# Relative attention on one core: a new cyclic order of the steps of a unit

## The chip, the cores and the metric

The kernel runs on one core of a Trainium2 chip. The metric is the device time of one execution in microseconds; lower is better. The core has a matrix engine (PE in the profile; its weight loads are PEld), a vector engine (DVE), a scalar engine (ACT), GpSimd (POOL) and SyncE (SP). Each runs its own instruction stream in order, and they wait for each other on semaphores. Transfers are issued by SP and by ACT here and carried out by 16 DMA engines that all queues share.

## The reference

The program is a block of four layers, each with a layer norm and a residual: relative attention, a mixture of experts, windowed attention, a second mixture of experts. The change touches only the relative attention (8 sequences of 512 tokens, 256 channels, 16 heads of 16 channels, 63 distance buckets). Cut to what matters:

```
q, k, v  = heads of x @ w_qkv.T             # q scaled by hd ** -0.5
attn     = q @ k.T
attn    += take(q @ rpe_k_table, bucket)     # bias by query and distance
attn    += take(k*scale @ rpe_q_table, bucket).T   # bias by key and distance
attn     = softmax(attn)
out      = attn @ v + segment_sum(attn, bucket) @ rpe_v_table
x        = x + out @ w_proj.T + b_proj
```

`bucket` is the distance j - i clipped to -31..31. Outside a band of 63 diagonals both biases depend only on the side of the diagonal, so the kernel puts those into the matrix product and adds only the band.

## The kernel before

`relative_stage` works through 32 units: 8 sequences `b` times 4 groups `g` of 4 heads. A unit has 4 query tiles of 128 rows, and the steps of a unit are written out by hand as a cycle of four slots, one for each tile, in three lists: `RELATIVE_ORDER` for PE (line 1599), `RELATIVE_SCALAR_ORDER` for ACT (1606), `RELATIVE_VECTOR_ORDER` for DVE (1613). Each engine executes its list in order, unit after unit; the waits are derived from the lists, so that the order is all that is chosen. Some steps work ahead: `LEAD` (1586) says by how many units.

The steps, by the names in the lists:

- `scores` t: PE computes the scores of tile t into four PSUM banks (L2038). It waits until all four heads of the tile before were exponentiated. DVE adds the window of biases `win` to the band and takes the row maxima (`max`, L2358 and L2359, one step for two heads), and ACT exponentiates (`exp`, L2144, two heads a step) into `prob`.
- `probs_T` 4t+h: PE transposes one head of the probabilities of the tile before (L2005) into one of two PSUM banks that are used in turn, and ACT (L2120) or DVE (L2342) copies it out. `band`, `bins_T` and `out` go through the same two banks, in the order of the PE list.
- `values`, `lower` (L2047, L2054): the products with v of two tiles before; `lower` needs the mask that POOL computes (L2219).
- `q`, `k`, `v`, `g_low`, `g_up`, `g_pos`, `s_neg`, `s_pos`, `bins`: products into the single bank `ps_w`, each of which needs the one before to be copied out.

Two chains go through DRAM. The first is the bias by key: `g_pos` and `g_up` of a unit end in `gbias` (halves 1 and 0). SP writes each half out (`bias_out`, L1879) and reads it back skewed by four transfers (`bias_back`, L1892) into `shifted`. `s_pos` needs half 1 of `shifted`, `s_neg` half 0; DVE adds them to the products (L2327) in `summed`. The second is the band: PE transposes `summed` (`band`, L2012), ACT copies it (L2124), POOL adds two small sums for each half of the band (`sums`, after its mask in the third slot), SP writes it out by four transfers (`band_rows`, L1903) and reads it back skewed into `win` by four transfers, one a tile (`windows`, L1912), which the first maximum of tile t of the next unit waits for. The probabilities near the diagonal go the other way: ACT issues a transfer of `prob` to DRAM (`home`, L2152) and one that reads it back skewed into `bins` (`bins_home`, L2160), for `bins_T`.

SP's list for a unit u is, in order: load of the next sequence's x (`load_x`, where g is 1), `bias_out` of both halves for u+2, `band_rows` for u+1, `bias_back` of both halves for u+2, `windows` for u+1, and the `store` of the heads of u-1 (L1917).

Of the kernel before, what the change touches and what calls it, by code (L numbers as in the profile page):

```python
# [29 lines left out]
HG = 4  # L30
# [1152 lines left out]
def window_stage(nc, tag, const, x_d, xnT_d, wqT_d, wkT_d, wvT_d, woT_d, gamma_d, bias_d, y_d):  # L1183
# [402 lines left out]
LEAD = {"q": 3, "v": 2, "k": 2, "g_pos": 2, "g_low": 2, "g_up": 2, "s_neg": 1, "s_pos": 1, "band": 1, "bins_T": -1, "bins": -1, "out": -1}  # L1586
# [6 lines left out]
    ("q", 0, 0), ("k", 0, 0), ("g_low", 0, 0), ("g_up", 0, 0), ("g_pos", 0, 0),  # L1593
    ("q", 1, 0), ("k", 1, 0), ("v", 0, 0), ("s_neg", 0, 0), ("s_pos", 0, 0), ("band", 0, 0), ("band", 0, 1),
    ("g_low", 1, 0), ("g_up", 1, 0), ("g_pos", 1, 0), ("q", 2, 0),
# [4 lines left out]
    ("scores", 0), ("k", 0), ("probs_T", 0), ("probs_T", 1), ("values", 0), ("s_pos", 0), ("probs_T", 2), ("lower", 0), ("probs_T", 3),  # L1600
    ("scores", 1), ("g_pos", 0), ("probs_T", 4), ("probs_T", 5), ("values", 1), ("s_neg", 0), ("probs_T", 6), ("lower", 1), ("probs_T", 7), ("v", 0),
    ("scores", 2), ("g_low", 0), ("probs_T", 8), ("probs_T", 9), ("values", 2), ("g_up", 0), ("band", 0), ("band", 1), ("probs_T", 10), ("lower", 2), ("probs_T", 11),
    ("bins_T", 0), ("bins_T", 1),
    ("scores", 3), ("q", 0), ("probs_T", 12), ("probs_T", 13), ("values", 3), ("bins", 0), ("probs_T", 14), ("lower", 3), ("probs_T", 15), ("out", 0),
]
RELATIVE_SCALAR_ORDER = [
    ("k", 0), ("probs_T", 0), ("home", 0), ("exp", 0), ("probs_T", 1), ("exp", 1), ("probs_T", 2),
    ("g_pos", 0), ("probs_T", 4), ("home", 1), ("exp", 2), ("probs_T", 5), ("exp", 3), ("probs_T", 6),
    ("g_low", 0), ("probs_T", 8), ("home", 2), ("exp", 4), ("probs_T", 9), ("band", 0), ("exp", 5), ("band", 1), ("probs_T", 10),
    ("x", 0), ("bins_T", 0), ("bins_T", 1),  # L1610
    ("q", 0), ("probs_T", 12), ("home", 3), ("exp", 6), ("probs_T", 13), ("exp", 7), ("probs_T", 14),
]
RELATIVE_VECTOR_ORDER = [
    ("max", 0), ("max", 1), ("s_pos", 0), ("probs_T", 3),
    ("max", 2), ("max", 3), ("o", 0), ("s_neg", 0), ("probs_T", 7), ("v", 0),
    ("max", 4), ("max", 5), ("g_up", 0), ("probs_T", 11), ("x", 0),
    ("max", 6), ("max", 7), ("bins", 0), ("probs_T", 15), ("out", 0),
]


# [932 lines left out]
```

## Time and profile before

| | us |
|---|---|
| time, median of 3 runs | 4486.95 (4482.99 to 4490.35) |
| the profiled execution, its own time | 4464.51 |
| its span | 4462.7 |
| PE busy | 3704.4 (83%) |
| DVE busy | 2467.6 (55%) |
| ACT busy | 1833.0 (41%) |
| POOL busy | 784.6 (18%) |

The span holds the whole program, and the units of the relative attention lie between about 130 and 1390 us of it. In the rows below, the times of a timeline are microseconds from the start of the span. An engine with a q behind its name (SPq, ACTq) is that engine's issuing of transfers; the time beside it is the issuing alone, and the landing is a number of its own. A busy PE is not PE at its peak, so the idle times and who ended them are read first.

### The profile page before, as it was taken

How to read it: one execution, taken by the hardware profiler on the slowest of the kernel's cores; microseconds unless marked ns; L12 is line 12 of the kernel's file. 1: busy time of each engine (PE TensorE's matmuls, PEld its weight loads, DVE VectorE, ACT ScalarE, POOL GpSimd, SP SyncE). 2: the span in 40 equal slices, each digit the busy share in tenths (PEclk: the TensorE clock that was granted, in tenths of full speed). 3: DMA queues.
4: the chain of work that ended last, by engine and by line, in shares of the span. 5: the costliest groups of instructions: out<-in, count | busy, mean ns of one | idle time of the engine just before them, and what ended most of it. 6: DMA issues, size and time to landing. Idle time of an engine off the chain costs nothing. (4 is left out here: it accounts for less than half of the span.)

```text
span 4462.7 us, 91470 instructions
## 1 busy us (share of the span) xinstructions
PE 3704.4 (83%) x32904; PEld 2935.2 (66%) x32904; DVE 2467.6 (55%) x5021; ACT 1833.0 (41%) x3784; POOL 784.6 (18%) x714
## 2 busy tenths in 40 slices
PE   4788888888886694799994799999999786599998
PEld 3455555555554584688883577777777676588887
DVE  4455555555554468565554455555454566755554
ACT  1455555555553230344441344444444331144443
POOL 0112212221121000233321010100101000133332
PEclk9899999999998896899996999999999788699999
DMA  4445455544554420444433100000000231244442
GB/s 173 135 133 140 137 150 136 146 135 131 149 144 130 155 80 12 138 124 119 124 90 115 48 12 15 11 13 12 11 15 14 83 118 50 81 120 126 113 113 52
DMA packets 383892, 423.79 MB, mean 95 GB/s; under 512 B 172896, under 2 KB 323296, under 8 KB 370016
## 3 DMA queue, kind: packets, MB, share of 16 engines
q1 hardware_dynamic: 223840, 319.05, 22.1%
q10 hardware_dynamic: 135168, 67.13, 5.4%
q0 software_dynamic: 24576, 33.57, 4.5%
q8 instruction: 186, 3.05, 0.3%
q14 instruction: 122, 1.00, 0.1%
HBM read 269.37 MB, written 150.27 MB: 94 GB/s over the span
## 5 line engine op out<-in xcount | busy, mean ns | idle before, releaser
L2005 PEld LDWEIGHTS a_ps_p<-a_ident,a_prob 128*128 128x128 f32 x2048 | 238.8, 144 | 251.3 <-ACT a_probT L2120 111.8
L2005 PE MATMUL a_ps_p<-a_ident,a_prob 128*128 128x128 f32 x2048 | 306.2, 284 | 107.1 <-ACT a_probT L2120 85.8
L2144 ACT ACTIVATE a_prob<-a_ps_s,a_low 128x512 f32<-128x512 f32 x512 | 327.0, 696 | 161.4 <-DVE a_low L2359 106.1
L2219 POOL TENSOR_TENSOR a_below<-a_probT,a_upper 128x512 f32<-128x512 f32 x128 | 165.6, 1294 | 1003.2 <-DVE a_probT L2342 551.0
L2359 DVE TENSOR_REDUCE a_low<-a_ps_s 128x2 f32<-128x1024 f32 x256 | 313.5, 1225 | 8.8
L2358 DVE TENSOR_TENSOR a_ps_s<-a_ps_s,a_win 128x320 f32<-128x320 f32 (+1 forms) x256 | 135.1, 528 | 275.4 <-PE a_ps_s L2038 139.3
L1476 ACT ACTIVATE b_prob<-b_score,b_low 128x256 f32<-128x256 f32 (+1 forms) x512 | 240.7, 474 | 27.0 <-PE b_ps_p L1418 23.8
L2120 ACT COPY a_probT<-a_ps_p 128x512 f32<-128x512 f32 x384 | 228.9, 596 | 21.3 <-PE a_ps_p L2005 21.3
L1428 PEld LDWEIGHTS b_ps_o<-b_v,b_probT 128*128 128x128 f32 x1792 | 227.2, 191 | 9.9 <-issue 0.9
L1428 PE MATMUL b_ps_o<-b_v,b_probT 128*128 128x64 f32 x1792 | 228.2, 267 | 0.7 <-DVE b_o L1562 0.7
L1549 DVE CUSTOM_DVE_ANT_0 b_score<-b_ps_s,b_bias 128x256 f32<-128x256 f32 (+1 forms) x512 | 184.8, 389 | 59.5 <-PE b_ps_s L1409 40.0
L1556 DVE COPY b_probT<-b_ps_p 128x512 f32<-128x512 f32 (+1 forms) x256 | 155.8, 622 | 103.4 <-PE b_ps_p L1418 99.8
L662 DVE TENSOR_TENSOR ge_raw<-ge_gelu,ge_ps_u 128x512 f32<-128x512 f32 x128 | 88.1, 688 | 192.6 <-ACT ge_gelu L646 190.6
L662 DVE TENSOR_TENSOR fe_raw<-fe_gelu,fe_ps_u 128x512 f32<-128x512 f32 x128 | 88.1, 689 | 192.3 <-ACT fe_gelu L646 186.2
L646 ACT ACTIVATE ge_gelu<-ge_ps_g 128x512 f32<-128x512 f32 x128 | 76.6, 598 | 285.0 <-PE ge_ps_u L625 285.0
L646 ACT ACTIVATE fe_gelu<-fe_ps_g 128x512 f32<-128x512 f32 x128 | 76.6, 598 | 284.5 <-PE fe_ps_u L625 280.3
L1448 ACT ACTIVATE b_square<-b_ps_w 128x512 f32<-128x512 f32 x128 | 76.4, 597 | 281.4 <-PE b_ps_w L1369 281.4
L1492 POOL TENSOR_TENSOR b_rrms<-b_ms,b_minus_half 128x2 f32<-128x2 f32 x32 | 22.7, 708 | 938.3 <-DVE b_ms L1522 938.3
L1519 DVE TENSOR_TENSOR b_raw<-b_ps_w,b_gamma 128x512 f32<-128x512 f32 x128 | 88.6, 692 | 164.3 <-ACT b_square L1448 164.0
L278 PE MATMUL n_ps_xT<-n_ident,n_xn 128*128 128x128 f32 x256 | 62.9, 426 | 123.9 <-DVE n_xn L387 123.9
L2342 DVE COPY a_probT<-a_ps_p 128x512 f32<-128x512 f32 x128 | 88.3, 690 | 139.4 <-PE a_ps_p L2005 139.4
L997 POOL DMA_INDIRECT x<-fe_eo,fe_index_scatter x64 | 103.9, 1624 | 349.0 <-DVE fe_eo L1124 334.3
(400 smaller groups left out, 10645.7 us busy)
## 6 DMA issues: line engine op xcount, KB each, us to landing
a_win<-band SPq DMA_DIRECT2D x128, 384.0 KB, 5.5
prob<-a_prob ACTq DMA_DIRECT2D x128, 384.0 KB, 3.5
xnT<-n_xnT SPq DMA_DIRECT2D x32, 512.0 KB, 3.0
shift<-a_gbias SPq DMA_DIRECT2D x64, 256.0 KB, 2.1
a_shifted<-shift SPq DMA_DIRECT2D x256, 64.0 KB, 2.7
a_bins<-prob ACTq DMA_DIRECT2D x128, 128.0 KB, 3.8
fe_gT<-in_WgT SPq DMA_DIRECT2D x16, 1024.0 KB
fe_uT<-in_WuT SPq DMA_DIRECT2D x16, 1024.0 KB
```

Source lines behind the costliest of these rows:

```text
L646: nc.scalar.activation(gelu[:, slot % 2, :], ps_g[slot % 2][:, :], ACT.Gelu).then_inc(gelu_ready, 1)
L662: nc.vector.tensor_tensor(raw[:, slot % 2, :], gelu[:, slot % 2, :], ps_u[slot % 2][:, :], ALU.mult).then_inc(h_ready, 1)
L1428: mm = nc.tensor.matmul(ps_o[:, h % 8 * BD:(h % 8 + 1) * BD], probT[:, k % 2, r, c, :], v[:, t - 1 + c, h * BD:(h + 1) * BD], start=(c == ...
L1476: nc.scalar.activation(prob[:, hh, lo * P:], score[:, hh, lo * P:], ACT.Exp, bias=low[:, hh:hh + 1], scale=-1.0, accum_out=rsum[:, t % 2, ...
L1549: nc.vector.tensor_tensor_reduce(out=score[:, hh, lo * P:], in0=ps_s[k % 2][hh % 2][:, hh // 2, lo * P:], in1=bias[:, h, lo * P:], scale=- ...
L1556: nc.vector.tensor_copy(probT[:, k % 2, :, lo:, :], ps_p[k % 2][:, :, lo:, :]).then_inc(copied, 1)
L2005: last = nc.tensor.transpose(bank[:, c * P:(c + 1) * P], prob[:, t % 2, h, 32 + c * P:32 + (c + 1) * P], ident[:, :])
L2120: last = nc.scalar.copy(probT[:, t % 2, h, :], ps_p[i][:, :])
L2144: nc.scalar.activation(prob[:, t % 2, h, 32:32 + T], ps_s[pair][:, r, :], ACT.Exp, bias=low[:, h:h + 1]).then_inc(exped, 1)
L2219: nc.gpsimd.tensor_tensor(below[:, t % 2, :, :], probT[:, t % 2, :, t * P:(t + 1) * P], upper[:, :].unsqueeze(1).to_broadcast([P, HG, P]), ...
L2358: ch.link(nc.vector.tensor_tensor(both[:, :, c0:c1], both[:, :, c0:c1], win[:, g % 2, t, 2 * pair:2 * pair + 2, x0:x0 + c1 - c0], ALU.add))
L2359: nc.vector.reduce_max(low[:, 2 * pair:2 * pair + 2], both[:, :, :], AX.X, negate=True).then_inc(maxed, 1)
```

## The change

The three lists, the prologue and SP's list are written anew; the instructions are the same ones. On PE, `band` goes from the third slot to the start of the second, `s_neg` from the second slot to the end of the first, `bins_T`, `bins` and `out` one slot earlier, `g_low`, `g_up` and `k` into the last slot, and `k` now leads by three units where it led by two. On ACT each slot begins with the transfers of `home` (before, a copy of `probs_T` stood ahead of them), and two copies of `probs_T` stand ahead of the exponentials where there was one; one copy of the second slot goes from ACT to DVE. On SP, `bias_out` and `bias_back` are split in their halves, and the list of unit u is: `bias_back` of half 0 for u+1, `band_rows` for u+1, `bias_out` of half 1 for u+2, `windows` for u+1, `bias_back` of half 1 for u+2, `load_x` (where g is 0), `store`, `bias_out` of half 0 for u+2. POOL's list is not changed.

```diff
--- before.py
+++ after.py
@@ -1583,38 +1583,37 @@
-LEAD = {"q": 3, "v": 2, "k": 2, "g_pos": 2, "g_low": 2, "g_up": 2, "s_neg": 1, "s_pos": 1, "band": 1, "bins_T": -1, "bins": -1, "out": -1}
+LEAD = {"q": 3, "k": 3, "v": 2, "g_pos": 2, "g_low": 2, "g_up": 2, "s_pos": 1, "s_neg": 1, "band": 1, "bins_T": -1, "bins": -1, "out": -1}
 TURNED = ("probs_T", "band", "bins_T", "out")
 WHOLE = ("q", "v", "k", "g_pos", "g_low", "g_up", "s_neg", "s_pos", "bins")
 TABLES = ("g_pos", "g_low", "g_up", "s_neg", "s_pos")
 RELATIVE_PROLOGUE = [
-    ("q", 0, 0), ("k", 0, 0), ("g_low", 0, 0), ("g_up", 0, 0), ("g_pos", 0, 0),
-    ("q", 1, 0), ("k", 1, 0), ("v", 0, 0), ("s_neg", 0, 0), ("s_pos", 0, 0), ("band", 0, 0), ("band", 0, 1),
-    ("g_low", 1, 0), ("g_up", 1, 0), ("g_pos", 1, 0), ("q", 2, 0),
+    ("q", 0, 0), ("k", 0, 0), ("g_pos", 0, 0), ("g_low", 0, 0), ("g_up", 0, 0), ("q", 1, 0), ("k", 1, 0), ("v", 0, 0),
+    ("s_pos", 0, 0), ("s_neg", 0, 0), ("band", 0, 0), ("band", 0, 1), ("g_pos", 1, 0), ("g_low", 1, 0), ("g_up", 1, 0),
+    ("q", 2, 0), ("k", 2, 0),
 ]
 RELATIVE_ORDER = [
-    ("scores", 0), ("k", 0), ("probs_T", 0), ("probs_T", 1), ("values", 0), ("s_pos", 0), ("probs_T", 2), ("lower", 0), ("probs_T", 3),
-    ("scores", 1), ("g_pos", 0), ("probs_T", 4), ("probs_T", 5), ("values", 1), ("s_neg", 0), ("probs_T", 6), ("lower", 1), ("probs_T", 7), ("v", 0),
-    ("scores", 2), ("g_low", 0), ("probs_T", 8), ("probs_T", 9), ("values", 2), ("g_up", 0), ("band", 0), ("band", 1), ("probs_T", 10), ("lower", 2), ("probs_T", 11),
-    ("bins_T", 0), ("bins_T", 1),
-    ("scores", 3), ("q", 0), ("probs_T", 12), ("probs_T", 13), ("values", 3), ("bins", 0), ("probs_T", 14), ("lower", 3), ("probs_T", 15), ("out", 0),
+    ("scores", 0), ("probs_T", 0), ("probs_T", 1), ("values", 0), ("probs_T", 2), ("s_pos", 0), ("lower", 0), ("probs_T", 3), ("s_neg", 0),
+    ("scores", 1), ("band", 0), ("band", 1), ("probs_T", 4), ("probs_T", 5), ("g_pos", 0), ("values", 1), ("probs_T", 6), ("lower", 1), ("probs_T", 7),
+    ("bins_T", 0), ("bins_T", 1), ("v", 0),
+    ("scores", 2), ("probs_T", 8), ("probs_T", 9), ("values", 2), ("probs_T", 10), ("bins", 0), ("lower", 2), ("probs_T", 11), ("q", 0), ("out", 0),
+    ("scores", 3), ("probs_T", 12), ("probs_T", 13), ("g_low", 0), ("values", 3), ("probs_T", 14), ("g_up", 0), ("lower", 3), ("probs_T", 15), ("k", 0),
 ]
 RELATIVE_SCALAR_ORDER = [
-    ("k", 0), ("probs_T", 0), ("home", 0), ("exp", 0), ("probs_T", 1), ("exp", 1), ("probs_T", 2),
-    ("g_pos", 0), ("probs_T", 4), ("home", 1), ("exp", 2), ("probs_T", 5), ("exp", 3), ("probs_T", 6),
-    ("g_low", 0), ("probs_T", 8), ("home", 2), ("exp", 4), ("probs_T", 9), ("band", 0), ("exp", 5), ("band", 1), ("probs_T", 10),
-    ("x", 0), ("bins_T", 0), ("bins_T", 1),
-    ("q", 0), ("probs_T", 12), ("home", 3), ("exp", 6), ("probs_T", 13), ("exp", 7), ("probs_T", 14),
+    ("home", 0), ("probs_T", 0), ("probs_T", 1), ("exp", 0), ("exp", 1), ("probs_T", 2), ("x", 0),
+    ("home", 1), ("band", 0), ("band", 1), ("probs_T", 4), ("probs_T", 5), ("g_pos", 0), ("exp", 2), ("exp", 3), ("bins_T", 0), ("bins_T", 1),
+    ("home", 2), ("probs_T", 8), ("probs_T", 9), ("exp", 4), ("exp", 5), ("probs_T", 10),
+    ("home", 3), ("q", 0), ("probs_T", 12), ("probs_T", 13), ("g_low", 0), ("exp", 6), ("exp", 7), ("probs_T", 14), ("k", 0),
 ]
 RELATIVE_VECTOR_ORDER = [
-    ("max", 0), ("max", 1), ("s_pos", 0), ("probs_T", 3),
-    ("max", 2), ("max", 3), ("o", 0), ("s_neg", 0), ("probs_T", 7), ("v", 0),
-    ("max", 4), ("max", 5), ("g_up", 0), ("probs_T", 11), ("x", 0),
-    ("max", 6), ("max", 7), ("bins", 0), ("probs_T", 15), ("out", 0),
+    ("max", 0), ("max", 1), ("s_pos", 0), ("probs_T", 3), ("s_neg", 0),
+    ("max", 2), ("max", 3), ("probs_T", 6), ("probs_T", 7), ("o", 0), ("v", 0), ("x", 0),
+    ("max", 4), ("max", 5), ("bins", 0), ("probs_T", 11), ("out", 0),
+    ("max", 6), ("max", 7), ("g_up", 0), ("probs_T", 15),
 ]
@@ -1868,28 +1867,25 @@
             def load_x(b):
                 sp.dma_start(xT[:, :, :], by_channel(xnT_d, b)).then_inc(xT_in, 16)
-            def bias_out(b, g):
+            def bias_out(b, g, i):
                 u = NG * b + g
-                for i, kind in ((1, "g_pos"), (0, "g_up")):
-
-                    if not (isinstance(u, int) and u == 0):
-                        hold(sp, shifted_in[i], 16 * HG * u, held)
-                    hold(sp, emptied, section(b, g, kind) + 1, held)
-                    sp.dma_start(scratch["shift"][i][:, 32:32 + T], gbias[:, i, :]).then_inc(gbias_out[i], 16)
-
-            def bias_back(b, g):
+                if not (isinstance(u, int) and u == 0):
+                    hold(sp, shifted_in[i], 16 * HG * u, held)
+                hold(sp, emptied, section(b, g, "g_pos" if i else "g_up") + 1, held)
+                sp.dma_start(scratch["shift"][i][:, 32:32 + T], gbias[:, i, :]).then_inc(gbias_out[i], 16)
+
+            def bias_back(b, g, i):
                 u = NG * b + g
-                for i, kind in ((1, "s_pos"), (0, "s_neg")):
-                    if not (isinstance(u, int) and u == 0):
-
-                        hold(sp, emptied, section(*unit_before(b, g, 1), kind) + 1, held)
-                    hold(sp, gbias_out[i], 16 * u + 16, held)
-                    for h in range(HG):
-                        rows_at = scratch["shift"][i]
-                        skewed = bass.AP(rows_at.tensor, rows_at.offset + 32 * h * R + 32 * i, [[R + 1, 32], [1, T]])
-                        sp.dma_start(shifted[32 * h:32 * h + 32, i, :], skewed).then_inc(shifted_in[i], 16)
+                if not (isinstance(u, int) and u == 0):
+
+                    hold(sp, emptied, section(*unit_before(b, g, 1), "s_pos" if i else "s_neg") + 1, held)
+                hold(sp, gbias_out[i], 16 * u + 16, held)
+                for h in range(HG):
+                    rows_at = scratch["shift"][i]
+                    skewed = bass.AP(rows_at.tensor, rows_at.offset + 32 * h * R + 32 * i, [[R + 1, 32], [1, T]])
+                    sp.dma_start(shifted[32 * h:32 * h + 32, i, :], skewed).then_inc(shifted_in[i], 16)
             def band_rows(b, g):
@@ -1925,27 +1921,33 @@
             sp.wait_ge(zeros_out, 16 * 2 * (NT + 1))
             def unit(b, g):
-                if g == 1 and not (isinstance(b, int) and b == B - 1):
-
-                    hold(sp, emptied, section(b, NG - 1, "k") + 1, held)
-                    load_x(b + 1)
-                if has_step(b, g, "k", 0):
-                    bias_out(*unit_after(b, g, 2))
                 if has_step(b, g, "band", 0):
+                    bias_back(*unit_after(b, g, 1), 0)
                     band_rows(*unit_after(b, g, 1))
-                if has_step(b, g, "k", 0):
-                    bias_back(*unit_after(b, g, 2))
+                if has_step(b, g, "g_pos", 0):
+                    bias_out(*unit_after(b, g, 2), 1)
                 if has_step(b, g, "band", 0):
                     windows(*unit_after(b, g, 1))
+                if has_step(b, g, "g_pos", 0):
+                    bias_back(*unit_after(b, g, 2), 1)
+                if g == 0 and not (isinstance(b, int) and b == B - 1):
+
+                    hold(sp, emptied, section(b, 2, "v") + 1, held)
+                    load_x(b + 1)
                 if has_step(b, g, "out", 0):
                     store(*unit_before(b, g, 1))
-
-            bias_out(0, 0)
-            bias_back(0, 0)
+                if has_step(b, g, "g_up", 0):
+                    bias_out(*unit_after(b, g, 2), 0)
+
+            bias_out(0, 0, 1)
+            bias_out(0, 0, 0)
+            bias_back(0, 0, 1)
+            bias_back(0, 0, 0)
             band_rows(0, 0)
-            bias_out(0, 1)
+            bias_out(0, 1, 1)
             windows(0, 0)
-            bias_back(0, 1)
+            bias_back(0, 1, 1)
+            bias_out(0, 1, 0)
             units(nc.sync, unit)
             store(B - 1, NG - 1)
             for p in range(2):
@@ -2004,7 +2006,7 @@
                     for c in range(NT):
                         last = nc.tensor.transpose(bank[:, c * P:(c + 1) * P], prob[:, t % 2, h, 32 + c * P:32 + (c + 1) * P], ident[:, :])
                 elif kind == "band":
-                    pe.wait_ge(emptied, section(b, g, "s_pos") + 1)
+                    pe.wait_ge(emptied, section(b, g, "s_neg") + 1)
                     for m in range(2):
                         t = 2 * k + m
                         for i in range(2):
```

## Rows read from the trace of the kernel before

**Rows 1.** Stretches: length; busy (x) of PE, PEld, DVE, ACT, POOL; clock; DMA share; GB/s.
```profile
162.10:1350.70 1188.60, 998.02 (x15747) 647.81 (x15750) 644.58 (x878) 634.62 (x1119) 239.77 (x241) 0.96 0.51 140
729.10:732.50 3.40, 0.00 (x0) 0.00 (x0) 3.30 (x5) 1.42 (x3) 0.00 (x0) 0.99 0.94 291
732.50:739.30 6.80, 6.28 (x76) 3.73 (x77) 4.04 (x7) 2.55 (x5) 1.28 (x1) 0.50 0.02 5
```

**Rows 2.** Timeline of PE: first scores of the second and of the last unit.
```profile
162.10 0.35 PE L2038 MATMUL a_ps_s<-a_k_low,a_q 32*32 32x32 f32 x16 [0.60 <-ACT a_prob L2144]
...
1350.66 0.34 PE L2038 MATMUL a_ps_s<-a_k_low,a_q 32*32 32x32 f32 x16
```

**Rows 3.** Waits between 162 and 1350 us: total us, times, longest us.
```profile
DVE a_ps_s L2358 <- DMA a_win<-band: 134.0, 30, 9.5
...
ACT a_prob L2144 <- issue: 42.8, 46, 1.3
```

**Rows 4.** Timeline of PE, the steps that the sum prices: start us, duration us.
```profile
700.38 2.05 PE L1982 MATMUL a_ps_w<-a_wv,a_xT 128*128 128x128 f32 x16 [0.51 <-DVE a_summed L2327]
...
744.06 0.88 PE L2038 MATMUL a_ps_s<-a_k_low,a_q 32*32 32x256 f32 x31 [0.60 <-ACT a_prob L2144]
...
745.38 1.12 PE L1986 MATMUL a_ps_w<-a_k_low,a_tables 128*128 128x512 f32 x2
...
747.30 1.08 PE L2047 MATMUL a_ps_o<-a_probT,a_v 128*32 128x128 f32 x32
...
750.86 0.65 PE L2005 MATMUL a_ps_p<-a_ident,a_prob 128*128 128x128 f32 x4
751.44 0.43 PE L2054 MATMUL a_ps_o<-a_below,a_v_step 128*32 128x128 f32 x8
...
765.14 0.50 PE L1977 MATMUL a_ps_w<-a_x_high,a_w_rest 128*128 128x512 f32 x1
...
766.65 1.04 PE L2005 MATMUL a_ps_p<-a_ident,a_prob 128*128 128x128 f32 x8
```

**Rows 5.** Timeline of PE and DVE where that unit's last slot and the next unit begin.
```profile
754.52 1.09 PE L2038 MATMUL a_ps_s<-a_k_low,a_q 32*32 32x384 f32 x32
...
768.93 0.50 DVE L2358 TENSOR_TENSOR a_ps_s<-a_ps_s,a_win 128x320 f32<-128x320 f32 x1 [4.15 <-DMA a_win<-band]
```

**Rows 6.** Timeline of POOL: the last band sum of that unit.
```profile
757.56 0.73 POOL L2212 TENSOR_TENSOR a_band<-a_band,a_same 128x256 f32<-128x256 f32 x1
```

**Rows 7.** Timeline of SP's queue in that unit.
```profile
756.80 3.82 SPq L1903 DMA_DIRECT2D band<-a_band  x4
760.97 3.77 SPq L1892 DMA_DIRECT2D a_shifted<-shift  x8
764.94 3.12 SPq L1912 DMA_DIRECT2D a_win<-band  x4
```

**Rows 8.** Transfers between 162 and 1350 us: KB each, median us from issue to landing.
```profile
a_win<-band SPq DMA_DIRECT2D x122, 384.0 KB, 5.5
...
a_shifted<-shift SPq DMA_DIRECT2D x239, 64.0 KB, 2.7
...
shift<-a_gbias SPq DMA_DIRECT2D x58, 256.0 KB, 2.1
heads<-a_o SPq DMA_DIRECT2D x29, 128.0 KB, 6.9
```

**Rows 9.** Timeline of SP's queue in the last unit, which has no biases to fetch.
```profile
1344.78 3.20 SPq L1903 DMA_DIRECT2D band<-a_band  x4
1349.20 3.50 SPq L1912 DMA_DIRECT2D a_win<-band  x4
```

**Rows 10.** SP's queue in the prologue, then what one tile query says of these eight transfers.
```profile
127.81 1.85 SPq L1912 DMA_DIRECT2D a_win<-band  x4
129.85 4.90 SPq L1892 DMA_DIRECT2D a_shifted<-shift  x8
...
DMA to landing us min/median/max: 3.8/5.0/6.4
```

## The prediction, made before the changed kernel ran

> **What bounds the kernel now.** I read the busy time by stretch first, then the waits, then one unit in the timelines of PE, DVE, POOL and SP, and last the landings of the transfers. From the first scores of the second unit to those of the last are 30 units in 1188.56 us [rows 2], so a unit takes 39.6 us. PE is busy 998.0 us of that [rows 1], 33.3 us a unit; the other 6.3 us are waits. No engine is full: the order is the bound. The longest wait that is worth anything is DVE's for the first window of a unit, 134.0 us in 30 waits, 4.5 us a unit [rows 3]. The reader sees where it comes from in one unit. Call the start of the scores of its last tile T, 754.52 [rows 5]. POOL's last band sum ends at T+3.8 [rows 6]. SP then writes the band (T+2.3), issues eight reads of the shifted biases (T+6.5) and only then the windows (T+10.4) [rows 7]; DVE takes the first window at T+14.4, after 4.15 us of idling [rows 5]. A second, smaller wait: ACT idles for its own issuing ahead of the exponentials, 42.8 us, 1.4 us a unit [rows 3].
>
> **Part by part: PE.** The instructions are the same, so I price them once [rows 4], from start to start: scores 1.3, a table or bins product and two `probs_T` 1.0 each (1.92 for both), one 0.6 (also `band`, `bins_T`, `out`), `values` 1.0, `lower` 0.5, `q` or `k` 1.5, `v` 2.05 in every second unit, 1.0 on average. The new slots then add up to: first 7.0, second 9.4, third 8.1, fourth 8.5, together 33.0 us, which agrees with the busy time. Beside that, scores, two maxima and an exponential follow each other in every slot: 1.3, then about 3.5 of DVE, then 1.5 of ACT, 6.4 us with the hand-overs, under every slot's PE work. Two copies ahead of the exponential cost ACT nothing, since they run while DVE takes the first maxima. `home` first in the slot is hidden by PE's scores; uncovered it would cost the 1.4 us a unit again. The copy that goes from ACT to DVE (0.7 us) falls after the maxima of a slot of 9.4 us, where DVE has room. So without transfers a unit would take 33 to 34 us. What is late next are the transfers, and there the order of SP decides.
>
> **SP's list.** I count from T again, with the next unit's first slot at T+8.5.
> - Band. `q` and `out` (2.1 us) now stand behind the last transpose of the third slot, so the mask starts some 0.6 us sooner against T, and the band writes are issued at T+1.7.
> - Windows. The last unit of before has nothing between band and windows: first window 4.4 us after the first band write, last one at 7.6 [rows 9]. So T+6.1 to T+9.3, where it was T+10.4 to T+13.2. The `bias_out` of half 1 that is put between them (0.35 us of issue) falls into the wait for the band's landing. A window lands in 5.5 us [rows 8], so the first is there at T+11.6, and DVE wants it at T+10.0. The wait shrinks from 4.5 to between 0 and 1.6 us. That is the gain: some 3 to 4 us a unit.
> - Shifted biases, half 1. Its four reads were issued ahead of the windows and are now behind them: T+9.7 to T+11.1 (0.47 us an issue [rows 7]). Landing takes 2.7 us where nothing is ahead [rows 8]. The trace has one place with the new order, the prologue: reads issued right behind four windows land in 3.8 to 6.4 us, median 5.0 [rows 10]. Bounds for the last of the four: T+13.8 and T+17.5; I take T+17, near the upper, since that is the same order and a `home` joins here. DVE wants them behind its two maxima, at T+13.4. In front of this wait stands everything of DVE; PE needs `s_pos` copied before it can do `s_neg`, and scores stand behind `s_neg`.
> - Half 0. Its `bias_out` is now last on SP, behind windows, reads, a `load_x` in one unit of four, and the store: T+12.1. Landing: 2.1 us alone, 6.9 us for the store, which stands at the same place behind the windows with half the bytes [rows 8]. So T+14.2 to T+19.0. Only then can the next unit's list begin with the four reads of half 0: 1.4 us to the last issue and 2.7 us to land, T+18.3 to T+23.1. DVE adds `s_neg` (0.7 us), and only behind that come `band` on PE, and DVE's next maxima: T+19.0 to T+23.8. Without transfers `band` would start at T+8.5+7.0+1.3 = T+16.8.
>
> From `band` to the next unit's T it is the rest of the second slot and the third: 8.1 + 8.1 = 16.2 us. This closes a ring: a unit takes 35.2 us at the lower bounds and 40.0 us at the upper. I take the upper, since both of its rows (the store, the prologue) show the very order that SP now has, and the lower ones show transfers with nothing ahead. To that come `load_x`, whose 512 KB go ahead of half 0 in every fourth unit (the windows' 1536 KB take 3.2 + 5.5 us [rows 8, 9], so 2 to 3 us, 0.5 a unit), and the clock. The granted clock is 0.96 over the units, and falls to 0.50, which is 1.2 GHz, for 6.8 us after a stretch in which PE did nothing for at least 3.4 us [rows 1]; PE would now idle twice in a row, about 3 us ahead of `s_neg` and 4 ahead of `band`. I take 1.5 us a unit more than now, between 0 and 3. Sum: 40.0 + 0.5 + 1.5 = 42.0 us a unit against 39.6, times 30: **+72 us**. The profiled execution of 4464.5 us would become 4537; the median of the timed runs is 22 us higher than that execution, so 4487 + 72 = 4559, rounded to 4560. First and last unit I leave as they are, with 10 us either way.
>
> The traces show a short transfer issued behind the windows landing late: 6.9 us for 128 KB where 256 KB alone take 2.1 [rows 8]. The Trainium skill, DMA: Bandwidth & Descriptors, section Queues, rings and completion order, says that each DMA engine consumes the descriptors of one ring in order, so all of SP's transfers stand in one line; by that rule alone the sum is the upper one, and it speaks against this change. The same section says that an engine takes turns between the rings of different issuers, packet by packet, by which a `home` issued by ACT would slow the windows too; no row here shows how much.
>
> **The rivals.**
> - *The shifted biases come in time.* The order costs only what SP issues, since the windows are spread out (first to last 3.2 us) and the short reads slip in between. For it: alone, reads land in 2.7 us. Then a unit takes 35.2 us to about 37.5; at 36.4 it is 3.2 x 30 = 97 us less, 4390 (4350 to 4430). It decides at the landing of half 0: with 2 us for clock and load, a unit is as long as before when that lands at T+20.7; sooner is faster.
> - *They cancel.* The ring has 39.6 us within 0.3: 4487.
> - *The window stays the bound*, the biases being on time: 33.0 + 1.6 = 34.6 us, 150 us less, 4337. Against it: half 0 has a DRAM round trip behind the windows.
> - *The change does less than it says*: only `home` moves out of the way. At most 1.4 x 30 = 43 us, 4444. It needs all the rest to be neutral, which the lists don't allow.
>
> **How the numbers follow.** The forecast (biases late, 4500 to 4650 as its own range, from a ring of 40 to 45 us) gets 0.58. Biases in time, with the window as bound among it, 0.30; the little gain 0.03; cancelled 0.09. Within 0.2%, about 9 us, is what a measurement of this kernel can tell from no change: faster 0.33, same 0.09, slower 0.58. The range takes the forecast's own up to 4645 and reaches down to 4400, which leaves the lower half of the fast cases out.
>
> **What would show it.** Right: DVE's wait for a window falls under 1.6 us a unit, and in its place stand waits of `a_summed` (L2327) for transfers, 3 us or more for the first and more for the second; PE idles ahead of `band` (L2012); the reads of `a_shifted` land in 4 to 6 us instead of 2.7; the granted clock over the units falls under 0.96. Wrong: `a_summed` waits for nothing and the PE busy share of a unit rises towards 33 of 35; or a new wait stands at ACT, whose list now begins with a transfer that waits for the one two tiles before.

## The result, and the profile after

The changed kernel took 4528.64 us, median of 4 runs (4512.37 to 4538.52), against 4484.97 us for the kernel before on the same chip; the ratio is 1.0098, 95% interval 1.0057 to 1.0139. That is 44 us, 1.0%, slower. The forecast was 4560 us, from 4487, slower by 72.

The units are where it happened: from the first scores of the second unit to those of the last it is now 1229.4 us, 41.0 us a unit, where it was 39.6 [rows 2]. Times 30 that is 41 of the 44 us. Two stretches of the changed kernel, all those units and then the one stretch behind the waits of a unit (length; busy time and instructions of PE, weight loads, DVE, ACT, POOL; granted clock; DMA share; GB/s):

```profile
162.86:1392.27 1229.41, 1034.81 (x15734) 655.96 (x15735) 663.01 (x909) 641.33 (x1088) 232.78 (x240) 0.90 0.48 136
751.30:758.20 6.90, 5.80 (x74) 3.22 (x74) 2.94 (x6) 0.34 (x1) 1.26 (x1) 0.50 0.41 114
```

The whole span and the busy times answer to the table ahead of the change; PE is busy 37 us longer over the same number of instructions, at a lower mean clock:

```profile
span 4510.6 us, 91482 instructions
...
PE 3741.7 (83%) x32904; PEld 2945.1 (65%) x32904; DVE 2485.6 (55%) x5053; ACT 1840.5 (41%) x3752; POOL 778.3 (17%) x714
```

In the units PE's granted clock went from 0.96 to 0.90 [rows 1]. PE is idle there hardly longer than before, 194.6 us against 190.6, but in longer pieces: 36 idle stretches of more than 3 us, 143 us together, where it had 5 with 24 us. So of the 41 us that the units lost, 37 are longer busy time of PE at the lower clock. The waits of the changed kernel between 162 and 1400 us (total us, times, longest us):

```profile
DVE a_summed L2329 <- DMA a_shifted<-shift: 199.3, 52, 6.8
...
DVE a_ps_s L2360 <- DMA a_win<-band: 103.9, 31, 4.9
...
PEld a_ps_w L1988 <- DVE a_summed L2329: 101.1, 25, 6.0
```

The first line did not exist before: DVE's wait for the shifted biases, 6.6 us a unit in two waits. The wait for the first window [rows 3] fell only from 134.0 to 103.9 us, but the row counts DVE's idling from its last instruction, PE's scores included; in the unit below the window is just 1 us late. One unit in the timelines, with T = 733.66, the scores of the last tile of the unit before (start us, duration us; in brackets the idle time ahead and what ended it). From this T to the next it is 39.3 us, one of the shorter units; where it matters, the mean over the 30 units of the trace stands beside it below. SP's queue first:

```profile
735.55 3.24 SPq L1899 DMA_DIRECT2D band<-a_band  x4
739.13 0.35 SPq L1876 DMA_DIRECT2D shift<-a_gbias  x1
739.68 2.85 SPq L1908 DMA_DIRECT2D a_win<-band  x4
742.89 2.88 SPq L1888 DMA_DIRECT2D a_shifted<-shift  x4
746.11 0.42 SPq L1913 DMA_DIRECT2D heads<-a_o  x1
746.79 0.34 SPq L1876 DMA_DIRECT2D shift<-a_gbias  x1
751.86 1.85 SPq L1888 DMA_DIRECT2D a_shifted<-shift  x4
```

The windows go out at T+6.0, where it was T+10.4 [rows 7]. Behind them stand the reads of half 1 (T+9.2), the store and the write of half 0 (T+13.1); the reads of half 0 can be issued only when that has landed (T+18.1, issued T+18.2). From the issue of half 1's reads to the store, the DMA engines are 96% busy, as the next to last number of this stretch says (columns as above):

```profile
742.90:746.70 3.80, 3.80 (x66) 2.36 (x48) 2.22 (x4) 2.01 (x4) 0.00 (x0) 1.00 0.96 327
```

DVE and PE in the same unit:

```profile
744.41 0.50 DVE L2360 TENSOR_TENSOR a_ps_s<-a_ps_s,a_win 128x320 f32<-128x320 f32 x1 [3.36 <-DMA a_win<-band]
...
750.61 0.69 DVE L2329 TENSOR_TENSOR a_summed<-a_ps_w,a_shifted 128x512 f32<-128x512 f32 x1 [2.77 <-DMA a_shifted<-shift]
...
755.82 0.69 DVE L2329 TENSOR_TENSOR a_summed<-a_ps_w,a_shifted 128x512 f32<-128x512 f32 x1 [3.92 <-DMA a_shifted<-shift]
```

```profile
741.93 0.34 PE L2040 MATMUL a_ps_s<-a_k_low,a_q 32*32 32x32 f32 x16
...
751.36 2.07 PE L1988 MATMUL a_ps_w<-a_q,a_tables 128*128 128x512 f32 x2 [3.65 <-DVE a_summed L2329]
753.36 0.92 PE L2040 MATMUL a_ps_s<-a_k_low,a_q 32*32 32x128 f32 x28
...
756.66 1.94 PE L2014 MATMUL a_ps_p<-a_ident,a_summed 128*128 128x128 f32 x8 [1.04 <-DVE a_summed L2329]
...
772.93 1.09 PE L2040 MATMUL a_ps_s<-a_k_low,a_q 32*32 32x384 f32 x32
```

PE idles 3.65 us ahead of `s_neg`, runs at half clock (the product takes 2.07 us instead of 1.12 [rows 4]), waits again ahead of `band`, and from `band` to the next T it is 16.3 us. Over the 30 units `band` begins at T+23.9 in the mean (T+23.0 here), and from there to the next T it is 17.2 us.

### The profile page after: what moved, and what is told of

Same layout as the page of the kernel before. It is cut to its first block and busy times, and to the rows that moved or that the text cites. A ratio compares the mean times of both kernels' runs of the same rounds, so it can differ in the third digit from the quotient of the medians.

```text
span 4510.6 us, 91482 instructions
## 1 busy us (share of the span) xinstructions
PE 3741.7 (83%) x32904; PEld 2945.1 (65%) x32904; DVE 2485.6 (55%) x5053; ACT 1840.5 (41%) x3752; POOL 778.3 (17%) x714
## 5 line engine op out<-in xcount | busy, mean ns | idle before, releaser
L2007 PE MATMUL a_ps_p<-a_ident,a_prob 128*128 128x128 f32 x2048 | 331.6, 299 | 25.1 <-ACT a_probT L2122 21.6
L2122 ACT COPY a_probT<-a_ps_p 128x512 f32<-128x512 f32 x352 | 196.2, 588 | 179.2 <-PE a_ps_p L2007 153.2
L2360 DVE TENSOR_TENSOR a_ps_s<-a_ps_s,a_win 128x320 f32<-128x320 f32 (+1 forms) x256 | 134.8, 526 | 155.4 <-DMA a_win<-band 103.9
L1549 DVE CUSTOM_DVE_ANT_0 b_score<-b_ps_s,b_bias 128x256 f32<-128x256 f32 (+1 forms) x512 | 184.9, 388 | 56.6 <-PE b_ps_s L1409 37.2
L1988 PE MATMUL a_ps_w<-a_q,a_tables 128*128 128x512 f32 x128 | 94.2, 827 | 101.8 <-DVE a_summed L2329 98.9
L2329 DVE TENSOR_TENSOR a_summed<-a_ps_w,a_shifted 128x512 f32<-128x512 f32 x64 | 44.2, 691 | 229.4 <-DMA a_shifted<-shift 203.2
L2344 DVE COPY a_probT<-a_ps_p 128x512 f32<-128x512 f32 x160 | 110.2, 689 | 109.0 <-PE a_ps_p L2007 106.5
```

The lines of the kernel that those rows point to most:

```text
L1549: nc.vector.tensor_tensor_reduce(out=score[:, hh, lo * P:], in0=ps_s[k % 2][hh % 2][:, hh // 2, lo * P:], in1=bias[:, h, lo * P:], scale=- ...
L2007: last = nc.tensor.transpose(bank[:, c * P:(c + 1) * P], prob[:, t % 2, h, 32 + c * P:32 + (c + 1) * P], ident[:, :])
L2122: last = nc.scalar.copy(probT[:, t % 2, h, :], ps_p[i][:, :])
```

## The experiments

My theory: all transfers stand in one line, that is, one issued behind others lands only when the DMA engines have worked off what was issued before it. The change put the short biases, which the new cycle wants in the first slot, behind the windows. Rivals: the first window is still the bound; ACT's transfers at the head of each slot are in the way; the new cycle has a bound of its own. Each run is given with its ratio to the kernel before on its own chip, and with the length of a unit; the edits of SP's and POOL's lists are shown as the list of unit u, shortened. The length is from the first scores of the second and of the last unit in its timeline (39.6 us before, 41.0 changed), and the lengths of slots are means over the same 30 units.

**1. The wait for the biases taken away.** The reads land in a spare tile of the same size; the tile that DVE adds is zeroed once.

```diff
+        landed = s.sb("landed", [P, 2, T])
-    sp.dma_start(shifted[32 * h:32 * h + 32, i, :], skewed)
+    sp.dma_start(landed[32 * h:32 * h + 32, i, :], skewed)
-    dve.wait_ge(shifted_in[i], 16 * HG * (NG * b + g) + 16 * HG)
```

> The changed kernel, with the four reads of each half landing in a spare tile, so that DVE adds a tile that was zeroed once and waits for no transfer; all transfers are issued as before. Left out: the shifted biases by key are not added inside the band. If the late biases are the cause (my theory), the two waits of a_summed and PE's idling ahead of band go, slots one and two fall from 11.5 and 13.2 us to about 8 and 10, a unit from 41.0 to 34 to 35 us, the time by some 180 to 200 us to about 4340. If the first window is the bound and the biases only arrive beside it (rival), at most 1 us a unit goes and the time stays above 4480. If ACT's transfers at the head of each slot or the clock are the cause, a unit stays near 41 us.

Measured: 4345.3 us, ratio 0.9732 (0.9709 to 0.9756), a unit 35.6 us, its first two slots 8.3 and 11.2 us (11.6 and 13.3 in the changed kernel). The transfers all ran, and 3.7% of the time before went with two waits. So the late biases cost 5.4 us a unit, with what the clock gives back (0.97 over the units, 0.90 in the changed kernel), far more than the 1.4 us that the change lost, and the new cycle is a good one in itself. The unit is about 1 us longer than I had expected. Two waits are left, for the window in the first slot and, in the second, PE's for ACT's copy of the band:

```profile
DVE a_ps_s L2361 <- DMA a_win<-band: 91.6, 28, 4.8
...
PE a_ps_p L2008 <- ACT a_band L2127: 47.9, 30, 3.3
```

The second is 1.6 us a unit. In the second slot ACT's list has `home` ahead of the band's copies, and this `home` waits until the `bins` of the tile two before have landed. Their read is issued at T+10.0, right behind SP's windows, and lands at T+17.9 in the mean; `home` goes out at T+18.1. In the changed kernel the same wait is there (T+17.6 and T+17.9), hidden under the later biases. So the order of the new cycle has a second weak place, which the forecast named only as a sign of being wrong.

**2. Half 1 out and back ahead of the band, on SP.**

```diff
-    band_rows(u+1)
     bias_out(u+2, 1)
+    bias_back(u+2, 1)
+    band_rows(u+1)
     windows(u+1)
-    bias_back(u+2, 1)
```

> The changed kernel with only SP's list altered: bias_out and bias_back of half 1 stand ahead of band_rows, which its data allow. My theory: half 1 lands long before it is wanted, so the first wait of a_summed goes; half 0 stays behind the windows but comes to its bias_out 3 us sooner (T+10 instead of T+13, T the scores of the last tile), so that its reads land at about T+19.7 instead of T+22.1. A unit falls from 41.0 to about 38.5 us, the time by some 70 us to 4455. Window theory: the windows are issued when they were, so nothing changes by more than 15 us.

Measured: 4498.81 us, ratio 1.0082 (1.0057 to 1.0106), a unit 40.2 us. A miss: 0.8 us gained where I had expected 2.5. The first slot fell from 11.6 to 7.9 us as it should, but the second rose from 13.3 to 16.2. One unit, with T = 724.15, on SP's queue and DVE:

```profile
734.29 0.83 SPq L1876 DMA_DIRECT2D shift<-a_gbias  x1
741.92 2.23 SPq L1888 DMA_DIRECT2D a_shifted<-shift  x4
```

```profile
747.13 0.69 DVE L2328 TENSOR_TENSOR a_summed<-a_ps_w,a_shifted 128x512 f32<-128x512 f32 x1 [8.21 <-DMA a_shifted<-shift]
```

The write of half 0 was issued at T+10.1 instead of T+13.1, took 7.5 us instead of 5.0, and its reads were issued at T+17.8 instead of T+18.2. That pair of units shows the effect at its strongest. In the mean of the 30 units of each trace the write was issued 3.7 us sooner and landed 1.5 us sooner (T+16.9, not T+18.4), and `band` began 1.0 us sooner (T+22.9, not T+23.9). So a transfer that is issued sooner behind the same windows keeps less than half of what it gained, here even with the reads of half 1 no longer ahead of it. The two waits are not a sum either: the first went, the second grew by most of it, since half 0 alone closes the ring.

**3. Whose transfers the line holds.** ACT's two transfers cut to one head of four, at the same places.

```diff
-    ... .rearrange("p (h x) -> p h x", h=HG), prob[:, t % 2, :, t * P:t * P + WIN]
+    ... .rearrange("p (h x) -> p h x", h=HG)[:, 0:1, :], prob[:, t % 2, 0:1, t * P:t * P + WIN]
-    act.dma_start(bins[:, g % 2, t, :, :], skewed)
+    act.dma_start(bins[:, g % 2, t, 0:1, :], skewed)
```

> The changed kernel with ACT's transfers cut to one head of four (96 KB and 32 KB instead of 384 and 128), at the same places and with the same waits. Left out: the sums by distance of three heads of four. It asks why the run with half 1 ahead gained so little: there bias_out of half 0 was issued 3 us sooner and landed when it always did. If ACT's transfers stand in the same line as SP's, as a share of the line of the first slot, the biases land 1.5 to 2.5 us sooner, a unit takes 38.5 to 39.5 us instead of 41.0 and the ratio to the kernel before is 0.985 to 1.000. If SP's queue alone sets the landings, the ratio stays at 1.010, and less than 10 us is gained.

Measured: 4460.96 us, ratio 0.9975 (0.9962 to 0.9989), a unit 39.3 us, 1.7 less than in the changed kernel. DVE's wait for the biases fell from 199.3 to 167.0 us, that for the windows from 103.9 to 89.4:

```profile
DVE a_summed L2330 <- DMA a_shifted<-shift: 167.0, 53, 5.7
DVE a_ps_s L2361 <- DMA a_win<-band: 89.4, 28, 4.2
```

So ACT's bytes delay SP's transfers, by the size that was expected. The reverse shows in the same trace: the small transfer of `prob`, 96 KB, takes 5.4 us in the mean where it is issued right behind SP's windows, and 1.6 to 2.0 us in the other three slots; in the changed kernel, with 384 KB, 7.3 us against 3.2 to 3.4. That ACT's bytes are also why run 2 gained so little is likely, but no run combines the two.

**4. Half 0 written out ahead of the windows,** alone and together with the edit of run 2.

```diff
     bias_out(u+2, 1)
+    bias_out(u+2, 0)
     windows(u+1)
     ...
     store(u-1)
-    bias_out(u+2, 0)
```

> The changed kernel with only bias_out of half 0 moved on SP from behind the store to ahead of the windows. It waits there for g_up (T+6.6), so the windows go out about 1 us later. My theory: its write no longer stands behind the windows, the reads of half 0 are issued at T+14.5 and land at T+19 behind those of half 1, which still land at T+17 to 18; band starts at about T+21 instead of T+22.9. A unit takes 37 to 39 us, the time falls by 60 to 110 us. Window theory: 1 us a unit slower, 30 us more.

Measured: 4442.23 us, ratio 0.9958 (0.9943 to 0.9972), a unit 38.2 us, as expected.

> The changed kernel with both moves on SP: half 1 out and back ahead of band_rows, half 0 out ahead of the windows. My theory: only the reads of half 0 are left behind the windows; issued at T+12 they land at about T+17.5, band starts at T+18.7, a unit takes 35 to 36 us, the time falls by some 160 us to about 4370, below the kernel before the change. Window theory: the windows are 1 us later, 30 us more than the changed kernel.

Measured: 4382.2 us, ratio 0.9808 (0.9780 to 0.9835), a unit 36.5 us, half a microsecond above what was expected. Both speak for the line and against the window theory: the windows went out 1.3 us later (T+7.3) and the time fell. Half 1 ahead was worth 0.8 us while half 0 was late, and 1.7 us once it was less so. The biases are still waited for, 2.2 us a unit:

```profile
DVE a_summed L2329 <- DMA a_shifted<-shift: 65.5, 24, 4.4
```

**5. The same order of SP in the old cycle.** First with `windows` ahead of `bias_back`, then with `bias_back` ahead of `band_rows`:

```diff
     band_rows(u+1)
+    windows(u+1)
     bias_back(u+2)
-    windows(u+1)
```

> The kernel before the change with one edit on SP: windows stand ahead of bias_back, the order of the changed kernel, in the old cycle. Line theory (all of SP's transfers stand in one line, and what matters is who is wanted first): the windows go out 3.7 us sooner, the wait for them falls from 4.5 to about 1.5 us a unit; the reads of the biases land late as in the changed kernel, at about T+17, but the old cycle wants them only at T+17 and 27, so nothing waits for them. A unit takes 37 us instead of 39.6, the time falls by 60 to 90 us. If putting the windows first costs the same wherever it is done (rival: the reads behind the windows are late in any cycle), a_summed waits here too and nothing is gained.

Measured: 4396.2 us, ratio 0.9833 (0.9812 to 0.9853), a unit 37.0 us.

> The kernel before the change with bias_back ahead of band_rows on SP; SP is idle there. The windows are issued right behind the band, at T+6.7, with nothing in line ahead of them and nothing behind but the store. Line theory: as the run with the windows first, or slightly better, 60 to 90 us below the kernel before. If the reads of the biases hold SP until T+4 because half 0 is written out late, the windows win only 2 us and the time 40 us.

Measured: 4380.91 us, ratio 0.9792 (0.9772 to 0.9811), a unit 36.8 us. Windows first is a gain of 1.7% in the old cycle; in the new cycle it is part of a loss, as the biases are wanted in the first slot and half 0 is still to be written out behind the windows. With the windows first, DVE waits 2.6 us a unit for the biases, which the forecast of this run had at nothing; with the biases first that wait is gone, and the unit is only 0.2 us shorter, so the old cycle has other work beside it. The waits for transfers, first with the windows first:

```profile
DVE a_summed L2326 <- DMA a_shifted<-shift: 77.3, 30, 3.5
...
DVE a_ps_s L2357 <- DMA a_win<-band: 51.5, 30, 4.8
```

Then with the biases first:

```profile
DVE a_ps_s L2357 <- DMA a_win<-band: 52.2, 31, 5.3
```

**6. What `home` at the head of the slot is worth.** In the changed kernel:

```diff
-    ("home", 0), ("probs_T", 0), ("probs_T", 1), ...
+    ("probs_T", 0), ("home", 0), ("probs_T", 1), ...
```

> The changed kernel with home back behind the first copy of probs_T in each slot, as it stood before. Line theory: the third and fourth slot grow by 0.3 to 1 us each, since ACT issues ahead of the exponentials; the first two are set by the transfers and hardly change, so up to 50 us slower than the changed kernel, ratio to the kernel before 1.010 to 1.022. Rival (the transfers of the probabilities at the head of the slot get in the way of the windows and the biases): the first two slots shrink by 1 us or more, and the time falls by 30 us or more.

Measured: 4541.42 us, ratio 1.0157 (1.0136 to 1.0179), a unit 41.4 us; the last two slots 8.0 and 8.6 instead of 7.9 and 8.2. The first two slots hardly change together, 24.8 us against 24.9. So `home` first was a part of the change that helped, by 0.4 us a unit, and its place at the head of the slot is no cause of the loss. Its bytes, wherever they are issued, are a part of it (run 3).

**7. The biases earlier by the cycle.** `g_low` and `g_up` in the third slot, `bins`, `q` and `out` in the fourth, and on SP both halves out and back ahead of `band_rows`.

> The changed kernel with g_low and g_up moved into the third slot, q, bins and out into the fourth, and on SP both halves of the biases out and back ahead of band_rows. Nothing stands ahead of the windows in line but the band, and nothing that anyone waits for stands behind them. Line theory: a_summed never waits, the first window is at most 1 us late because the last slot is longer, a unit takes 34 to 35 us, the time is 150 us below the kernel before, ratio 0.965. If there is a further cause in the new cycle (ACT's transfers, PE's clock), a unit stays above 36 us.

Measured: 4406.74 us, ratio 0.9843 (0.9818 to 0.9868), a unit 37.2 us, 2 to 3 us more than expected. The waits for the biases are gone, but not those for the windows:

```profile
DVE a_ps_s L2357 <- DMA a_win<-band: 178.1, 31, 10.3
```

SP's queue and POOL in one unit show why (T = 676.2, from the slots of the unit):

```profile
676.31 0.34 SPq L1876 DMA_DIRECT2D shift<-a_gbias  x1
679.39 2.64 SPq L1888 DMA_DIRECT2D a_shifted<-shift  x4
682.38 2.68 SPq L1899 DMA_DIRECT2D band<-a_band  x4
685.64 3.74 SPq L1908 DMA_DIRECT2D a_win<-band  x4
```

```profile
680.72 0.74 POOL L2211 TENSOR_TENSOR a_band<-a_band,a_same 128x256 f32<-128x256 f32 x1
```

The round trip of half 0 holds SP until T+5.8, while the band was ready at T+5.3 at the latest and its first half sooner. And POOL's sums are late in themselves: PE and ACT are done with the band in the second slot, but POOL adds its sums behind the mask of the third. So the windows go out at T+9.4, later than in the changed kernel. That led to the next run.

**8. The band sums a slot earlier,** the one list that the change had left alone. In the changed kernel, POOL:

```diff
     for t in range(NT):
         mask(tile before t)
-        if t == 2: sums(u+1)
+        if t == 1: sums(u+1)
```

> The changed kernel with one edit on POOL: the band sums stand behind the mask of the second slot instead of that of the third. The change had moved band a slot earlier on PE and ACT, but POOL still added its sums only at T+0.4 to T+3.4. Line theory: the band is written out some 7 us earlier, the windows and the reads of half 1 have landed long before the first slot, bias_out of half 0 (T+6.7, when g_up is done) meets an empty line, its reads land at T+12 to 13 before DVE wants them at T+15.5. All transfer waits go, a unit takes 33.5 to 34.5 us, the time is 160 to 190 us below the kernel before, ratio 0.958 to 0.965. If the new cycle has another bound (ACT's transfers, PE's clock), a unit stays above 36 us.

Measured: 4281.44 us, ratio 0.9594 (0.9573 to 0.9615), a unit 33.1 us: 4.1% below the kernel before, 5% below the changed one. SP's queue in one unit, with T = 658.06 and the next unit's first slot at 666.3:

```profile
652.60 3.27 SPq L1899 DMA_DIRECT2D band<-a_band  x4
656.21 0.35 SPq L1876 DMA_DIRECT2D shift<-a_gbias  x1
656.76 2.42 SPq L1908 DMA_DIRECT2D a_win<-band  x4
659.53 2.07 SPq L1888 DMA_DIRECT2D a_shifted<-shift  x4
661.92 0.41 SPq L1913 DMA_DIRECT2D heads<-a_o  x1
664.77 0.34 SPq L1876 DMA_DIRECT2D shift<-a_gbias  x1
668.91 1.88 SPq L1888 DMA_DIRECT2D a_shifted<-shift  x4
```

The windows are issued at T-1.3 instead of T+6.0, half 0 is written at T+6.7, as soon as `g_up` is done, and its reads are issued at T+10.9 instead of T+18.2. The order on SP is still that of the change; only the band is ready sooner. What the tile query says of the biases, and a stretch that holds the units (columns as above):

```profile
  DVE a_summed L2329: 3.0, 5
```

```profile
163.00:1200.00 1037.00, 985.61 (x16358) 633.32 (x16357) 693.67 (x942) 656.37 (x1127) 247.41 (x246) 0.99 0.58 165
```

3.0 us of waiting for the biases in place of 199.3, and none for a window; PE is busy 95% of the stretch at a clock of 0.99.

> The same with home behind the first copy of probs_T in each slot: what the place of home is worth once transfers are no bound. ACT's issuing (0.5 and 0.6 us and the gaps between) then stands ahead of the exponentials: 0.4 us a slot, 1.5 us a unit, 45 us more than the run with home first. If it is hidden, under 10 us.

Measured: 4296.32 us, ratio 0.9630 (0.9605 to 0.9654), a unit 33.5 us. The place of `home` is worth 15 us here, not 45. The two intervals overlap slightly, but every execution with `home` first was faster (4284.7 us at most) than every one without (4287.4 at least), and the unit, 0.4 us longer, says the same as run 6. That most of the issuing hides beside the copies is my reading; no run shows it.

> The kernel before with bias_back ahead of band_rows, and POOL's band sums ahead of the mask of the third slot. The sums end at about T+1.2 instead of T+3.8, so the windows come 2.6 us sooner and no maximum waits for one any more (1.7 us a unit did in the run with the biases first alone). The second slot, 8.7 us there, and the others are then ACT's and PE's own: a unit takes 36 us, 20 to 40 us less than with the biases first alone, ratio 0.971 to 0.975. A mask that comes 2.8 us later could hold lower in the next slot; then nothing is gained.

Measured: 4375.02 us, ratio 0.9797 (0.9773 to 0.9821), a unit 36.5 us against 36.8 with the biases first alone, no difference in the time that can be told. The windows went out 1.7 us sooner (T+5.1, not T+6.7) and are no longer waited for, as the first line below shows, against 52.2 us above. The old cycle cannot use that: its third slot stays at 10.6 us and its fourth at 9.1, where the new cycle has 8.0 and 8.3, and ACT's exponentials wait for its own issuing:

```profile
DVE a_ps_s L2357 <- DMA a_win<-band: 6.6, 3, 3.0
...
ACT a_prob L2143 <- issue: 63.3, 65, 1.3
```

The second row is 2.1 us a unit and is absent from the waits of the kernel of run 8. The old cycle's unit is 3.4 us longer than that kernel's, all of it in these two slots; how much of it the issuing makes is not shown.

## Why the prediction was right, point by point

- *Direction and cause.* Right. The ring through `bias_out`, `bias_back`, `s_neg` and `band` is the bound; run 1 shows its price, run 4 that the order of SP makes it in this cycle, and run 8 that it is none with the same order once the band is ready sooner.
- *Slots without transfers, 7.0, 9.4, 8.1 and 8.5, together 33.0 us.* Measured in run 8: 7.3, 9.4, 8.0, 8.3, together 33.1, and from `band` to the next T 16.1, where 16.2 was forecast.
- *Band and windows.* Band issued at T+1.7, measured T+1.9; windows T+6.1, measured T+6.0.
- *Half 1.* Added at T+17.0 by the forecast, T+16.95 in the unit shown and T+17.3 in the mean of the 30. This was the value taken from the prologue's order [rows 10], not from the median landing [rows 8].
- *Half 0.* The chain came out where it was forecast, by errors that cancel. In the mean of the 30 units its write was issued at T+13.4, not T+12.1, and landed in 5.0 us, not 6.9; from there to DVE's add it took 4.6 us, where 4.1 was forecast; `band` came at T+23.9, with `load_x` among it, instead of T+23.8. The store's 6.9 us stood for the write, but in the kernel before it is issued 0.6 us after the last window, and the write now comes 4.4 us after it. That more of the line has been worked off by then is my reading of the shorter landing. That the sum of the three agrees to 0.1 us is luck.
- *Load and clock, 0.5 and 1.5 us: the term that was mis-sized.* The seven units with a `load_x` have their `band` 1.7 us later than the others, 0.4 us a unit. The others have it at T+23.5, 0.3 us sooner than forecast. The clock fell, to 0.90, and PE's work behind the waits ran at 1.2 GHz; from `band` to the next T it is 17.2 us in the mean, 1.0 more than the 16.2 of the sum, where 1.5 had been allowed for the clock. Together that is the 1.0 us by which the unit was forecast too long (42.0, measured 41.0), half of it in the term of the clock, and it makes up the 28 us between the forecast loss of 72 us and the measured 44. PE's busy time grew by 1.2 us a unit; what share of the 1.0 us behind `band` is the clock's alone no run separates. The idle times meant to lower the clock were forecast as 3 us ahead of `s_neg` and 4 ahead of `band`; in the unit shown they are 3.7 and 1.0, since the scores stand between the two.
- *The window's wait under 1.6 us a unit.* As the row is counted, wrong: 3.4 us. In the unit shown, DVE began 2.5 us after the scores began, where it is 1.5 in slots that wait for nothing, so it was 1 us late: the mechanism holds and the test was badly chosen.
- *The other signs.* The two waits of `a_summed` are there, 2.8 and 3.9 us in the unit shown. The reads land in 5.0 to 5.7 us only for half 1; for half 0, behind an emptied line, in 2.4 to 3.0, and the median of all is 3.7, under the 4 to 6 forecast. The wait at ACT that was named as a sign of being wrong is there too, under the longer ones (run 1).
- *`home` first: hidden, and 1.4 us a unit if uncovered.* Hidden it is, but its gain is 0.4 us a unit (runs 6 and 8).
- *The rival on the fast side* (the biases come in time, 36.4 us a unit) did not happen in the changed kernel. Run 4 has its length, 36.5 us, but not its cause: there DVE still waits for the biases.
- *What I did not see.* That POOL's list was left where it was, though I had timed its sums. I treated them as given and looked for the price of the order behind them. One line there was worth 7.9 us a unit.

The Trainium skill's rule on rings that I had weighed (DMA: Bandwidth & Descriptors, Queues, rings and completion order: the descriptors of a ring are taken in order) fits the traces: reads behind the windows landed late in the changed kernel, in 5.0 to 5.7 us in the unit shown, and the reads behind an emptied line in 2.4 to 3.0. The order of landing is not strict, though: in 29 of the 30 units the first read, issued behind the fourth window, landed before it. Its second rule, that an engine takes turns between the rings of different issuers packet by packet, was open. Run 3 shows that ACT's transfers delay SP's. In the changed kernel ACT's transfer of `prob`, issued at 742.18 right behind SP's fourth window, took

```profile
DMA to landing us min/median/max: 7.9/7.9/7.9
```

from issue to landing, where the median between 162 and 1390 us is

```profile
prob<-a_prob ACTq DMA_DIRECT2D x120, 384.0 KB, 3.2
```

It landed after all the windows that SP had issued before it, much as if there were one line for both. But the DMA engines are nearly full there, and no run separates the turn-taking from bandwidth, so this stays an observation.

## What to carry to other kernels

When a step moves, look for every engine that handles its data, POOL and the issuing queues too: the step is only as early as the last list that was left alone, and one moved line there made a 1% loss a 4.1% gain. Price a transfer by what stands in line ahead of it at the new place, from a row with that order (here the prologue had it), not by its median landing; issuing it sooner into a full line brings less than it seems, here 1.5 us of 3.7. A chain with a DRAM round trip should start ahead of bulk transfers, or be wanted late, as in the old cycle, where the same order gained 1.7%. And read the mean of many units beside the one that you show: here the one unit was 1.7 us short of the mean, and would have put the error in the wrong term.

## What the runs showed of the hardware

- Transfers of SP and ACT delay each other. With ACT's bytes cut to a quarter, DVE waited less for SP's and the kernel took 1.2% less than the changed one (ratios 0.9975 and 1.0098). ACT's 384 KB took 7.3 us in the mean where they were issued right behind SP's windows, and 3.2 to 3.4 in the other slots of the changed kernel.
- A write of 256 KB, behind four windows of 384 KB each and the transfers beside them, landed at T+18.4 when it was issued at T+13.4, and at T+16.9 when it was issued at T+9.7 (means of 30 units): 5.0 and 7.3 us. The DMA engines were 96% busy at 327 GB/s in one such stretch.
- PE's granted clock was 0.96 over the units of the kernel before, 0.90 over those of the changed one and 0.99 over the stretch of the fastest run, with the same instructions. PE's idle time in the units was nearly the same in the first two, 190.6 and 194.6 us, but in the changed kernel it lay in 36 stretches of more than 3 us where there had been 5.
